# A further wait on TensorE in front of GpSimd's stores of the expert results

**Profiler page.** The page is one execution under the profiler, slowest core; times in us unless marked ns, Lnnn a source line. Parts: engine busy times, 40 slices in busy tenths (PEclk is TensorE's granted clock), DMA queues, the critical chain, the costliest instruction groups (busy, mean ns, idle before and its releaser), DMA issues.

```text
span 872.5 us, 17059 instructions
## 1 busy us (share of the span) xinstructions
PE 711.7 (82%) x4988; PEld 621.2 (71%) x4988; DVE 490.1 (56%) x1679; ACT 324.6 (37%) x872; POOL 547.7 (63%) x558
## 2 busy tenths in 40 slices
PE   5689797988888786767699998999998978971395
PEld 3567676767676666644587898999988978970385
DVE  2337878787777777755756653544334433340285
ACT  2224333333424242313044564565454555420032
POOL 0000177777777777676777777777777777777241
PEclk9898989897979796959589997998988999885598
DMA  8202041414141413111354344444434434311695
GB/s 199 77 0 89 12 141 60 143 62 142 58 145 56 138 53 108 51 58 51 101 146 122 107 123 116 120 115 127 119 104 127 109 99 115 104 40 51 259 408 216
DMA packets 89949, 97.47 MB, mean 112 GB/s; under 512 B 21836, under 2 KB 73780, under 8 KB 89859
## 3 DMA queue, kind: packets, MB, share of 16 engines
q1 hardware_dynamic: 67043, 58.45, 23.6%
q0 software_dynamic: 20992, 36.74, 12.5%
q10 hardware_dynamic: 1824, 1.19, 0.5%
HBM read 55.02 MB, written 42.34 MB: 112 GB/s over the span
## 4 chain that ended last, share of the span: by engine, by line
PE 42%; DVE 22%; issue 13%; POOL 11%; DMA 7%; SPq 2%; ACT 2%; POOLq 0%; ACTq 0%; DVEq 0%
POOL y_dram L452 11%; DMA arena<-y_dram 4%; PE fa L1203 3%; PE fc L1128 3%; PE pb L1153 3%; DMA y_dram<-arena 3%; PE pa L1153 2%; PE ba L1349 2%; PE bb L1349 2%; PE fc L1370 2%; PE fb L1128 2%; PE ba L1133 2%; PE pa L1370 2%; PE fb L1370 2%; DVE arena L708 2%
## 5 line engine op out<-in xcount | busy, mean ns | idle before, releaser
L452 POOL DMA_INDIRECT y_dram<-arena x272 | 266.8, 981 | 85.5 <-issue 74.0
L433 POOL DMA_INDIRECT rows_dram<-rows x256 | 256.2, 1001 | 97.6 <-issue 76.4
L424 POOL TENSOR_TENSOR rstd<-var_eps,minus_half 128x2 f32<-128x2 f32 (+1 forms) x24 | 24.4, 1016 | 135.5 <-DVE var_eps L650 135.5
L607 ACT ACTIVATE arena<-weights 128x176 f32 x384 | 99.0, 337 | 13.7 <-DVE arena L1013 13.2
L1128 PE MATMUL fb<-arena 128*128 128x128 f32 x384 | 53.6, 283 | 14.6 <-DVE arena L708 14.0
L1067 DVE TENSOR_TENSOR arena<-bb,arena 128x512 f32<-128x512 f32 x34 | 23.5, 692 | 72.7 <-DMA y_dram<-arena 64.1
L1128 PEld LDWEIGHTS fb<-arena 128*128 128x128 f32 x384 | 48.7, 195 | 21.0 <-DVE arena L708 13.5
L1128 PEld LDWEIGHTS fc<-arena 128*128 128x128 f32 x384 | 50.0, 197 | 15.2 <-ACT arena L511 7.7
L1349 PE MATMUL bb<-weights,arena 88*128 x336 | 51.0, 306 | 12.0 <-DVE arena L1101 10.8
L1067 DVE TENSOR_TENSOR arena<-ba,arena 128x512 f32<-128x512 f32 x34 | 23.5, 692 | 66.4 <-DMA y_dram<-arena 61.7
L596 ACT ACTIVATE arena<-fb 88x512 f32<-88x512 f32 x39 | 23.1, 593 | 91.8 <-PE fc L1370 81.9
(11 more groups left out here) (297 smaller groups left out, 1497.1 us busy)
## 6 DMA issues: line engine op xcount, KB each, us to landing
arena<-y_dram SPq DMA_DIRECT2D x16, 1024.0 KB, 11.9
arena<-rows_dram SPq DMA_DIRECT2D x192, 76.0 KB
weights<-experts SPq DMA_DIRECT2D x16, 608.0 KB, 6.2
arena<-rows_dram SPq DMA_DIRECT2D x128, 38.0 KB
y_dram<-arena POOLq DMA_INDIRECT x272
rows_dram<-rows POOLq DMA_INDIRECT x256, 2.3
xc<-x_chan SPq DMA_DIRECT2D x8, 256.0 KB, 3.8
x_res<-x_tok SPq DMA_DIRECT2D x8, 256.0 KB, 3.0
```

Of the source, the lines that this page charges most:

```text
L424: pool.tensor_tensor(rstd[b % 2][:, 0:tiles], var_eps[b % 2][:, 0:tiles], minus_half[:, 0:tiles], ALU.pow).then_inc(S.rstd_done, 1)
L433: pool.indirect_dma_start(rows_dram, bass.IndirectOffsetOnAxis(ap=slot_of(a)[:, i, k:k + 1], axis=0), rows[:, NT * a + i, :], None).then_i ...
L452: pool.indirect_dma_start(y_dram, bass.IndirectOffsetOnAxis(ap=go_to[:, t:t + 1], axis=0), y_sb[q % YRING][:, i, :], None, bounds_check=B ...
L607: ins = act.activation(w_here[n % 2][:, (parts(q) * i + h) * 2 * I:(parts(q) * i + h + 1) * 2 * I], weights[:, bass.ds(at[i], 2 * I)], ACT ...
```

**Old kernel.**

- median of 3 runs: 875.96 us (872.43 to 876.13)
- profiled execution, its own time: 874.27 us
- its span in the profile: 872.5 us
- granted TensorE clock, mean: 0.866 of full speed
- busy: TensorE, its weight loads: 711.7 us, 621.2 us
- busy: VectorE, ScalarE, GpSimd: 490.1 us, 324.6 us, 547.7 us
- chain that ended last, from 480 to 872 us: GpSimd's stores (L452) 25.0%, issue 20.5%, DMA `arena<-y_dram` 8.2%

**Computes.**

```python
x = _layernorm(x + attn(x))                       # first part
scores = sigmoid(x @ gate_w.T)
topk_idx = ...                                    # 8 of 64 experts for each token
topk_w = 2.5 * scores[topk_idx] / sum(scores[topk_idx])
rw = zeros(T, E).at[token, topk_idx].add(topk_w)
def _mlp(x, gw, uw, dw):
    return (silu(x @ gw.T) * (x @ uw.T)) @ dw.T
routed = einsum('eth,te->th', vmap(_mlp)(x, Wg, Wu, Wd), rw)
x = _layernorm(x + routed + _mlp(x, Sg, Su, Sd))  # second and third part
```

**Change tried.**

`gu_mm` counts the steps whose gate and up products TensorE has finished. In front of the four stores of quad q, which is step s, GpSimd now waits also until s+4 steps are counted, that is until gate and up of step s+3 are done, or of the last step near the end. The two waits that stood there (for the store addresses and for the result itself) stay.

```diff
             for q in range(QUADS):
+
+                pool.wait_ge(S.gu_mm, min(STEP_OF[q] + 4, LAST))
                 pool.wait_ge(S.go_done, q + 1)
                 pool.wait_ge(S.ye_done, STEP_OF[q] + 1)
                 for i in range(4):
```

**Forecast.** The prediction took GpSimd's stores to bound the second part from first to last. It added 4.0 us for quad 8's later start to 875.96 us, giving 880.0 us, 0.45% more, range 877 to 884 us.

**Effect.** Change in run time: +0.44%.

The changed kernel takes 876.22 us in the median of 35 executions (871.55 to 879.59), the kernel before 872.61 us beside it (35 executions, 869.24 to 876.13). The ratio is 1.0044, 95% interval 1.0032 to 1.0056: slower by 3.8 us, a real difference that stays under half a per cent.

A forecast was written before the change was run, and what follows sets the result against it.

The forecast's parts named there:

- The main cause: GpSimd's stores in the second part: they bound the kernel, with no slack from quad 8 on, 239 periods or 307 us.
- The size: At quad 8's first store: it starts at 508.5 us instead of 504.55 us, adding 4.0 us, 0.45% of the time.
- The hand-over from a finished product to GpSimd's store: Between TensorE's product and GpSimd's store: the step to GpSimd was put at 0.7 us, an estimate read from quad 8.
- the base of the sum: Whole kernel before the change: its time was taken as 875.96 us, to which 4.0 us was added.
- Met waits cost nothing: At GpSimd's 68 added waits: one that is met before GpSimd gets to it costs nothing.
- The last such place is quad 8: Where GpSimd has caught up with TensorE: quad 8 is last to wait; quad 17, moved to 554.8 us, keeps 1.1 us.
- The rival: TensorE some 4 us later around quads 15 to 17: about 3 us more, 883 us; slower was given 0.43.

**Why the prediction was half right.**

A quad is four tiles of expert results, which GpSimd writes with four stores; a step is one of the 78 pieces of TensorE's work in the second part, and from quad 8 on quad q is step q+10. The new wait holds the stores of a quad until TensorE has done the gate and up products of three steps on. Distances "by the trace" run from the end of step 0's up product to the last store, 367.6 us in the kernel before.

- **The main cause was named, and is shown.** GpSimd issues its 272 stores back to back, one every 1.285 us, and has no slack from quad 8 on, 307 us before its last store, as the prediction said. With the change, quad 8's stores wait until TensorE has done step 21's products, which end at 503.68 us in the trace after, and the first store begins at 504.45 us. Counted from step 0's product that is 3.9 us later than before, and the last store and the third part move with it. With that one wait alone the kernel took 1.0046 times the time before (1.0024 to 1.0068), the whole change 1.0044 (1.0032 to 1.0056). With quad 8's wait set two steps deeper it took 1.0128 times (1.0100 to 1.0156); the last store came 11.0 us later by the trace, where 10.8 us were expected.
- **The size was right.** The prediction added 4.0 us. The traces have 3.9 us between the end of step 0's up product and the last store, the medians 3.6 us, the ratio 3.8 us. The hand-over from a finished product to GpSimd's store was put at 0.7 us by an estimate; it is 0.77 or 0.78 us at the three quads that wait so (4, 6 and 8).
- **The step that failed is the base of the sum.** The prediction took 875.96 us, the middle of three executions that went from 872.43 to 876.13 us, and got 880.0 us with a range from 877 to 884. Over 35 executions the kernel before takes 872.61 us, 3.35 us less. 872.6 plus 4.0 would be 876.6; measured were 876.22 us, under the range. Two of the three numbers lay at 876, and I read them as the kernel's time. That was bad luck in part, since they are among the three highest of the 35; but the low end had to leave room for the lowest of them plus the 4.0 us, 876.4 us, and the profiled execution's own 874.27 us pointed lower too. Part of the spread, at least, lies ahead of the change: step 0's up product ended anywhere from 440.2 to 444.2 us in the eight traces, one each of the kernel before, the changed one and six variants of it.
- **Met waits cost nothing**, as the prediction said. With the 38 waits from quad 30 on the stores kept their pace: 194.07 us from quad 30's first store to the last one, 194.12 us in the kernel before.
- **"The last such place is quad 8" holds only behind a late quad 8.** The prediction took quad 8 for the last quad at which the product comes after the store could have begun. It checked quad 17 after it had been moved by 4.0 us, which is right for this change, and found 1.1 us to spare. In the trace after, 0.14 us were left: step 30 ended 0.85 us later than in the trace before, counted from step 0, and the hand-over takes 0.07 us more than I put. But the wait of quad 17 would have been late by 3.0 us by itself, that of quad 9 by 2.7 us. Hence taking out the waits of quads 6 and 8 gave back only 1.4 of the 3.9 us by the trace, and nothing that the times resolve (1.0043, 1.0023 to 1.0064), and the waits of quads 15 to 18 alone cost 2.6 us by the trace (1.0054, 1.0030 to 1.0078). The loss is a maximum over several candidates that lie close together, and not one quad's property. The times of these variants do not differ from each other beyond their intervals; what separates them is one trace of each.
- **The rival did not come about.** A TensorE some 4 us later around quads 15 to 17 would have given 883 us. It was up to 2.5 us later at step 27, the product for which quad 14 waits, in the traces of the other kernels; with the whole change the 3.9 us of delay already covered that.
- **GpSimd as the pace.** The Trainium skill, "GPSIMD Engine Reference", section "When to use GPSIMD", says that a DMA issued there has its descriptors made by a pair of that engine's cores. The trace agrees in that GpSimd is busy for 0.98 us with each store of 128 rows, before and after alike, and none of its idle time in front of these stores was ended by a transfer: in the view of that line only issue, VectorE and, after, TensorE end it. That GpSimd's own work sets the pace, and not the transfers, is argued from this; no run changed either.

Open: what the profile does not show is why in one execution the first part ends 4 us earlier. GpSimd's first store of the second part came 19.1 or 19.3 us after step 0's products in two of the eight traces and 16.5 to 16.7 us in the others. In all of them it follows straight on the scatters of the first part, which are 1.265 us apart; in the two, 15 scatters began after step 0's products, and 13 in the others, which is the 2.5 us. One of the two has no new wait ahead of quad 15, so the change is not needed for it; why TensorE was two scatters ahead there stays open.

**What to carry to other kernels.**

A wait added to an engine that sets the pace cost, in these kernels, the largest lateness of what it waits for, over all places behind which there is no slack, and not their sum. List that lateness for every place from the trace before, with the hand-over included (the time from the end of the product to the start of the store that waited for it); where several are close, taking out the worst gives back only the distance to the next. And with an effect of half a per cent, add it to a base whose spread is known: three executions that are 4 us apart do not give it.

**What the runs showed of the hardware that I had not expected.**

- The hand-over to GpSimd is steady. A store whose wait ends last began 0.77 or 0.78 us after the product's end at quads 4, 6 and 8 of the changed kernel, and at quads 8, 9, 14 and 15 of its variants, whether GpSimd had been idle for 0.95 or for 9.23 us. Between two stores whose waits are met GpSimd is idle for only 0.30 us.
- In every kernel that had the new wait at quad 4, the second store of that quad began 0.69 or 0.70 us after the end of the first instead of 0.30 us (at 481.56 us after). It did not happen at quads 6 and 8, which waited about as long. The idle time before it does not bring it about: in the kernel without the waits of quads 6 and 8, GpSimd was idle for only 0.34 us in front of quad 4's first store, and the 0.69 us came all the same. The cause is open.
